# Block maxima of a windowed attention: 64 queries by 128 keys against 32 queries by 96 keys

### What is the reference?

```python
def _L0_attn_ref(x, w_qkv, w_out, b_out):          # x (4, 512, 128), H = 16 heads of 8, WINDOW = 64
    qkv = jnp.einsum('bsi,oi->bso', x, w_qkv)
    q, k, v = (heads(t) for t in jnp.split(qkv, 3, axis=-1))
    scores = jnp.einsum('bhqd,bhkd->bhqk', q, k) / jnp.sqrt(HD)
    allowed = (j <= i) & (i - j < WINDOW)
    attn = jax.nn.softmax(jnp.where(allowed, scores, -jnp.inf), axis=-1)
    ctx = jnp.einsum('bhqk,bhkd->bhqd', attn, v)
    return jnp.einsum('bso,po->bsp', ctx, w_out) + b_out
...
x = _layernorm(x + attention(x))
x = _layernorm(x + experts(x))                      # 2 of 8 experts per token, sums of both
```

### What was edited?

The maxima are found in blocks of 32 queries by 96 keys. A window has two such blocks, one per PSUM bank h. Four heads lie side by side on the partitions (`q_quarters`, 4 x 32 queries) and four along the columns (4 x 96 keys = 384). Each bank now holds all 16 heads of one block of queries, where it held 8 heads of both. So all maxima come from four slots of keys, which ScalarE makes; GpSimd's `key_slots` is gone. The mask is written only on the first and the last 32 of a block's 96 keys (256 columns), since the middle 32 are open to all; the first block of a sequence has the full mask of 384 columns. `spread_top` writes 4 x 64 columns on 64 partitions. The shift matmul becomes two of 256 columns, with different weights for the left and right half of the bank. ScalarE makes four `q_quarters` per unit, each of 256 columns, in place of two `q_halves`. Some constants are added at the start: `rep_b` on GpSimd, more parts of `shift_w` on VectorE.

```diff
+QB = 32
+BLOCK_KEYS = WINDOW + QB
...
-            def key_slots(u):
-                i = u[1] % 2
-                wait(eng, k_hi, ucount(u, 1, 1))
-
-                wait(eng, s_filled, ucount(u, 8, -8))
-                eng.tensor_tensor(k_slots[i][:, 4:8, :],
-                                  k_parts[:, 0, :].bitcast(F32).unsqueeze(1).to_broadcast([P, 4, KEYS]),
-                                  slot_col[:, 4:8].unsqueeze(2).to_broadcast([P, 4, KEYS]),
-                                  ALU.mult).then_inc(slots_high, 1)
...
-                for half in range(2):
-
-                    eng.activation(q_halves[i][:, :, half, :],
-                                   q_parts[:, 0, :].bitcast(F32).rearrange("p (w q) -> p w q", w=WIN),
-                                   ACT.Copy, scale=half_col[:, half:half + 1]).then_inc(halves_ready, 1)
+                for quarter in range(4):
+
+                    eng.activation(q_quarters[i][:, :, quarter, :],
+                                   q_parts[:, 0, :].bitcast(F32).rearrange("p (b q) -> p b q", q=QB),
+                                   ACT.Copy, scale=quarter_col[:, quarter:quarter + 1]).then_inc(quarters_ready, 1)
...
-                                  s_bank[h][:, :].rearrange("p (s k) -> p s k", s=4), AX_X,
+                                  s_bank[h][:, 0:4 * BLOCK_KEYS].rearrange("p (s k) -> p s k", s=4), AX_X,
...
-                eng.tensor_tensor(shift[a][half][r, :, :], top[a][r, :].unsqueeze(2).to_broadcast([64, 8, QT]),
-                                  delta[r, :].unsqueeze(1).to_broadcast([64, 8, QT]),
+                eng.tensor_tensor(shift[a][half][r, :, :].rearrange("p s (b q) -> p b s q", b=2),
+                                  top[a][r, :].rearrange("p (b s) -> p b s", b=2).unsqueeze(3).to_broadcast([64, 2, 4, QB]),
+                                  delta_block[r, :].unsqueeze(1).unsqueeze(1).to_broadcast([64, 2, 4, QB]),
...
-                    eng.matmul(s_bank[h][:, :], ident_b[:, :], mask_q[:, first:first + 1, :].to_broadcast([P, 4, P]),
-                               start=True, stop=False)
-                    eng.matmul(s_bank[h][:, :], q_halves[i][:, w, :, :],
-                               k_slots[i][:, 4 * h:4 * h + 4, QT * w:QT * w + P],
-                               start=False, stop=True).then_inc(s_filled, 1)
+                        edges = [x.rearrange("p s (e k) -> p s e k", k=QB)[:, :, 0:3:2, :]
+                                 for x in (scores, masks.unsqueeze(1).to_broadcast([P, 4, BLOCK_KEYS]))]
+                        eng.matmul(edges[0], rep_b[:, h, :, :].rearrange("p g q -> p (g q)"), edges[1],
+                                   start=True, stop=False, skip_group_check=True)
+                    eng.matmul(scores, q_quarters[i][:, 2 * w + h, :, :].rearrange("p g q -> p (g q)"),
+                               k_slots[i][:, :, at:at + BLOCK_KEYS],
+                               start=False, stop=True, skip_group_check=True).then_inc(s_filled, 1)
...
-                    eng.matmul(t_bank[h][:, :], shift_w[:, h, first, :], shift[a][h][:, :, :], start=False,
-                               stop=True, skip_group_check=True).then_inc(t_filled, 1)
+                    for l in range(2):
+                        ins = eng.matmul(t_bank[h][:, 256 * l:256 * l + 256], shift_w[:, h, l, first, :], shift[a][h][:, :, :],
+                                         start=False, stop=(l == 1), skip_group_check=True)
+                    ins.then_inc(t_filled, 1)
```

More of the change, by code:

```diff
@@ L153, in moe_layer_program @@
         k_parts = sb("k_parts", [P, 2, KEYS], F32R)
-        q_halves = [sb(f"q_halves{i}", [P, WIN, 2, QT], F32R) for i in range(2)]
-        k_slots = [sb(f"k_slots{i}", [P, 8, KEYS], F32R) for i in range(2)]
+        q_quarters = [sb(f"q_quarters{i}", [P, 2 * WIN, 4, QB], F32R) for i in range(2)]
+        k_slots = [sb(f"k_slots{i}", [P, 4, KEYS], F32R) for i in range(2)]
         q_stack = [sb(f"q_stack{i}", [P, 4, 4, UNIT], F32R) for i in range(2)]
@@ L159, in moe_layer_program @@
         top = [sb(f"top{a}", [P, 8]) for a in range(2)]
-        shift = [[sb(f"shift{a}{h}", [P, 8, QT], F32R) for h in range(2)] for a in range(2)]
+        shift = [[sb(f"shift{a}{h}", [P, 4, QT], F32R) for h in range(2)] for a in range(2)]
         probs = [[sb(f"probs{i}{a}", [P, HEADS * QT]) for a in range(2)] for i in range(2)]
@@ L585, in _ @@
             step(eng.tensor_copy(ident_b[:, :], ident[:, :]))
+            step(eng.memset(rep_b[:, :, :, :], 0.0))
+            for b in range(2):
+                r = slice(QB * b, QB * b + QB)
+                step(eng.tensor_copy(rep_b[r, b, :, :], ident_b[r, r].unsqueeze(1).to_broadcast([QB, 4, QB])))
             eng.nop().then_inc(masks_ready, 1)
@@ L777, in queries @@
                 wait(eng, q_lo, ucount(u, 1, 0))
-                wait(eng, halves_ready, ucount(u, 2, 0))
+                wait(eng, quarters_ready, ucount(u, 4, 0))
                 eng.activation(q_parts[:, 0, :], unit_bank[:, 0:UNIT], ACT.Copy, scale=SCALE).then_inc(q_hi, 1)
@@ L791, in keys @@
                 wait(eng, k_lo, ucount(u, 1, 0))
-                wait(eng, slots_high, ucount(u, 1, 0))
-                wait(eng, slots_low, ucount(u, 4, 0))
+                wait(eng, slots_ready, ucount(u, 4, 0))
                 eng.copy(k_parts[:, 0, :], unit_bank[:, 0:KEYS]).then_inc(k_hi, 1)
@@ L937, in beside_maxima @@
                     r, o = slice(64 * half, 64 * half + 64), slice(64 - 64 * half, 128 - 64 * half)
-                    eng.memset(shift_w[r, half, :, :].bitcast(F32), -1.0).then_inc(shift_const, 1)
-                    eng.tensor_copy(shift_w[o, half, :, :], mask_f[o, :, :]).then_inc(shift_const, 1)
+                    for l in range(2):
+                        for own in range(2):
+                            g = 64 * half + QB * (l if own else 1 - l)
+                            eng.memset(shift_w[g:g + QB, half, l, :, :].bitcast(F32), -1.0 if own else 0.0).then_inc(shift_const, 1)
+                    eng.tensor_copy(shift_w[o, half, :, :, :],
+                                    mask_f[o, :, :].unsqueeze(1).to_broadcast([64, 2, 2, P])).then_inc(shift_const, 1)
                     for a in range(2):
                         eng.tensor_copy(shift[a][half][o, :, :],
-                                        delta[o, :].unsqueeze(1).to_broadcast([64, 8, QT])).then_inc(shift_const, 1)
+                                        delta[o, :].unsqueeze(1).to_broadcast([64, 4, QT])).then_inc(shift_const, 1)
                 for i in range(2):
```

48 lines of the change are left out of this document (27 added, 21 removed).

### What did one profiled run look like?

How to read it: one execution, slowest core, us unless ns; L and a number is a source line. 1 busy time by engine, 2 the same in 40 slices (tenths; PEclk the granted TensorE clock), 3 DMA queues, 4 the chain that set the end, 5 groups by cost and what they waited for, 6 DMA issues and landing times.

```text
span 328.4 us, 7553 instructions
## 1 busy us (share of the span) xinstructions
PE 254.0 (77%) x1727; PEld 175.7 (53%) x1727; DVE 252.1 (77%) x707; ACT 148.1 (45%) x394; POOL 187.5 (57%) x292
## 2 busy tenths in 40 slices
PE   3486789799796979978758787799999999997000
PEld 1144566576565657656535554666677666675000
DVE  5699979999989999999674678577787777774091
ACT  3446365736555564654512563244443344433033
POOL 6849063777768777777765365224455555555251
PEclk9999799989799997999976999799999999999555
DMA  4643444476566677565623011221112111110432
GB/s 136 180 123 99 126 125 110 137 188 193 159 201 155 183 206 191 169 169 183 229 98 73 3 42 48 70 63 48 43 47 57 35 41 43 49 32 6 147 141 96
DMA packets 33987, 36.48 MB, mean 111 GB/s; under 512 B 4972, under 2 KB 30062, under 8 KB 33824
## 3 DMA queue, kind: packets, MB, share of 16 engines
q1 hardware_dynamic: 30864, 29.69, 31.9%
q0 software_dynamic: 2336, 4.37, 4.0%
q10 hardware_dynamic: 752, 2.03, 1.9%
HBM read 25.48 MB, written 11.05 MB: 111 GB/s over the span
## 4 chain that ended last, share of the span: by engine, by line
PE 43%; DVE 27%; issue 15%; DMA 5%; SPq 3%; ACT 3%; DVEq 2%; POOL 1%; ACTq 0%; POOLq 0%
PE bank L1541 9%; PE bank L1513 8%; DVE shift L960 6%; PE bank L1504 6%; DVE top L950 4%; PE bank L1339 2%; PE bank L1536 2%; PE bank L1341 2%; PE bank L1529 2%; PE bank L1358 2%; PE bank L1361 2%; PE bank L1375 2%; DMA w_up<-expert_out 1%; DMA expert_out<-probs,tile_x 1%; PE bank L1385 1%
## 5 line engine op out<-in xcount | busy, mean ns | idle before, releaser
L718 POOL DMA_INDIRECT expert_out<-probs,tile_x x39 | 40.5, 1039 | 58.0 <-DVE probs L1245 56.4
L816 ACT ACTIVATE probs<-bank 128x512 f32<-128x512 f32 x64 | 35.1, 595 | 52.8 <-PE bank L1361 52.8
L960 DVE TENSOR_TENSOR shift<-top,delta 64x512 fp32r<-64x512 f32 x64 | 48.2, 754 | 2.5 <-PE bank L1361 1.1
L667 POOL DMA_INDIRECT routed<-rows,place x32 | 34.3, 1073 | 21.8 <-issue 16.9
L950 DVE TENSOR_REDUCE top<-bank 128x4 f32<-128x512 f32 x64 | 42.0, 682 | 2.2 <-PE bank L1341 1.5
L1541 PE MATMUL bank<-w_up,x_unit 128*128 x78 | 42.3, 625 | 0.0
L1250 DVE TENSOR_TENSOR w_rows<-bank,b_up 128x512 f32<-128x512 f32 x39 | 26.9, 689 | 18.1 <-PE bank L1541 18.0
L1513 PE MATMUL bank<-w_gate,x_all 128*128 x156 | 40.3, 381 | 0.5 <-DVE v_aug L1236 0.5
L1504 PEld LDWEIGHTS bank<-w_down,xT 128*128 128x128 f32 x156 | 21.0, 193 | 32.2 <-issue 32.2
L1341 PE MATMUL bank<-k_slots,q_halves 128*128 128x512 f32 x64 | 37.5, 642 | 0.0
L889 ACT COPY x_unit<-bank 128x128 f32<-128x128 f32 x39 | 10.3, 264 | 53.8 <-PE bank L1521 53.8
(11 more groups left out here) (173 smaller groups left out, 563.9 us busy)
## 6 DMA issues: line engine op xcount, KB each, us to landing
k_stack<-k_scratch SPq DMA_DIRECT2D x28, 160.0 KB
q_stack<-q_scratch SPq DMA_DIRECT2D x62, 64.0 KB
tile_x<-routed SPq DMA_DIRECT2D x39, 65.0 KB, 1.8
k_scratch<-k_parts SPq DMA_DIRECT2D x7, 320.0 KB, 2.5
q_scratch<-q_parts SPq DMA_DIRECT2D x8, 256.0 KB, 2.2
w_up<-in_L_ffn_w_dram SPq DMA_DIRECT2D x16, 128.0 KB
w_gate<-in_L_ffn_wg_dram SPq DMA_DIRECT2D x8, 256.0 KB
b_up<-in_L_ffn_b_dram SPq DMA_DIRECT2D x2, 1024.0 KB
```

The source lines that it names most:

```text
L667: eng.indirect_dma_start(routed, bass.IndirectOffsetOnAxis(ap=place[i][:, k:k + 1], axis=0), rows[i][:, k, :], None, bounds_check=SPARE + ...
L718: eng.indirect_dma_start(expert_out, bass.IndirectOffsetOnAxis(ap=tile_x[i][:, P:P + 1].bitcast(I32), axis=0), y[i][:, :], None, bounds_ch ...
L816: eng.activation(probs[t[1] % 2][a][:, 512 * h:512 * h + 512], t_bank[h][:, :], ACT.Exp).then_inc(probs_ready, 1)
L960: eng.tensor_tensor(shift[a][half][r, :, :], top[a][r, :].unsqueeze(2).to_broadcast([64, 8, QT]), delta[r, :].unsqueeze(1).to_broadcast([6 ...
```

### How long did it take before?

| what | value |
|---|---|
| median of 3 runs | 330.24 us (330.13 to 331.91) |
| the profiled execution | 330.35 us, span of the core 328.4 us |
| busy in the span: PE, DVE, ACT, POOL | 77%, 77%, 45%, 57% |
| mean granted TensorE clock | 0.92 of full speed |
| first 57 us | constants, first units, first steps |
| 57 to 151 us | ten slots of the attention, all engines in their full pattern |
| 151 to about 172 us | last attention slots, table of tiles |
| 172 to 328 us | tiles of the experts' part and the last layer norm |

### Faster or slower?

The kernel now needs 3.6% less time.

| | before | after |
|---|---|---|
| median of 4 runs, us | 330.19 (328.99 to 331.91) | 318.72 (316.68 to 319.78) |
| ratio of after to before | | 0.9638, 95% interval 0.9597 to 0.9679 |
| profiled execution, us; span, us | 330.35; 328.4 | 318.13; 316.3 |
| busy in the span: PE, DVE, ACT, POOL | 77%, 77%, 45%, 57% | 76%, 69%, 48%, 50% |

The change makes the kernel 3.6% faster. Forecast were 319.8 us and a range of 313 to 325.5.

The account below looks back on a forecast made before the run. VectorE, held up by GpSimd's key slots, was taken as the bound. 330.35 - 7.4 (ten slots) - 1.4 (last three) - 2.4 (start) + 0.8 (clock) = 319.95, told as 319.8 us median; range 313 to 325.5.

Parts of the forecast that it names:

- What bounds: Ten attention slots: VectorE, 94% busy, is the bound; GpSimd's k_slots holds it up about 2.05 us in each even slot.
- VectorE's share: Attention slots: shorter reductions and spreads save 1.54 us, the hold-up 2.05; VectorE then needs 6.7 us odd, 6.8 even.
- TensorE's share: Attention slots: maxima cost 0.34 us less per window, shift matmuls 0.08 more per slot, added weight loads taken as hidden.
- The loop: TensorE's turn to ScalarE's o_raw and back: 8.7 us even, 8.6 odd; ten slots at 8.65 give -7.4 us.
- The last slots: Three slots to 164.25 us, set by GpSimd's 7.27 less some 0.3: 6.8 each, -1.4 us.
- The start: Start of the kernel: x_all and the first stacks come earlier; -2.4 us, ends 0 and -6.
- The clock: Attention: low-clock stretches of about 3.4 us land on the path, up to 1.7 us each; +0.8, ends 0 and +6.
- TensorE alone (307): Rival: ScalarE's chain hides, slots are TensorE's packed work, 7.3 us on average; total 307 us; chance 0.08.
- The stacks: Rival, a transfer or queue: stacks land later, slots stop at about 9.1 us, total 324.8 us; chance 0.17.
- Slower by the clock: Rival: low clock becomes usual in the loop; 336 us with ten more stretches, 380 with all at 1.2 GHz; chance 0.05.
- The rest: The part behind the slots, with no changed line after 172 us: forecast difference 0.

Follow-up runs that it names:

- Experiment 4: Kernel before the change, GpSimd's key slots cut to 16 of 320 columns from the third unit on, VectorE's instructions as long as before; 320.33 us.
- Experiment 3: Changed kernel plus an unused GpSimd multiplication of 1280 columns in even slots, where the key slots were made; 320.94 us.
- Experiment 7: Changed kernel with GpSimd's addition to x_all at the start cut into eight pieces of 256 columns; 316.96 us.
- experiment 2: Changed kernel with two of ScalarE's four key slots ahead of the second pair of exponentials in even slots; 319.8 us.
- 6: Changed kernel plus one more VectorE multiplication of 256 columns behind each spread_top; 322.81 us.
- experiment 1: Changed kernel with ScalarE's copy of o_raw ahead of the four q_quarters copies in odd slots; 312.99 us.
- 5: Changed kernel with two of the four q_quarters copies from the third unit on, the other two left stale; 315.42 us.
- 9: Changed kernel with o_raw ahead of the q_quarters copies and x_all's addition in eight pieces; 309.54 us.
- 8: Changed kernel with o_raw ahead of the q_quarters copies and two key slots ahead of the exponentials; 313.06 us.
- 10: Changed kernel with o_raw ahead of the q_quarters copies, two key slots ahead of the exponentials and x_all's addition in eight pieces; 309.34 us.

### Why was the prediction right, and where it was not?

**What bounds.** Right. Experiment 4 shows that the end of the hold-up alone brings 330.8 to 320.3 us. Experiment 3 shows that shorter VectorE work makes even the hold-up nearly harmless, 320.9 us. Either part takes VectorE from the bound or down to the level of the next one, so they don't add up: 10.5 and 9.9 us apart, each against its own runs of the kernel before, 11.5 together.

**VectorE's share.** Right. Reductions cost 549 ns (forecast 555), spreads 419 (427), and `chosen` 0.16 and 0.17 us. Pieces of 32 columns cost nothing extra.

**TensorE's share.** Right. Two matmuls of 256 columns with two weight loads run from 71.69 to 71.93, 0.24 us, as one of 512 did in 0.23. The estimate of 107 ns per load from the Trainium skill (TensorE: Matmul & The Clock Gate, LDWEIGHTS) isn't seen on the path: the profile has f32 loads of 188 ns on the average, and they lie beside matmuls.

**The loop.** Right in kind, and mis-sized in odd slots. Even slots take 8.65 to 8.73 us (forecast 8.7), the last of the ten 8.46. Their two pieces miss by as much as each other: 75.64 to 80.44 is 4.80 (forecast 5.01), 80.44 to 84.37 is 3.93 (forecast 3.7), so the sum is partly luck. Odd slots take 8.12 to 8.20, the last 7.95, where the text has "4.9 + 3.7 = 8.6". Its second piece is right, 71.93 to 75.64 = 3.71 us. The first is 67.46 to 71.93 = 4.47. "In the odd one some 0.3 us are a wait for GpSimd's rows" took out too little. From the turn to the transposes behind x1_T (L1303) TensorE took 2.12 us before, in the slot from 104.94, and takes 1.52 after, in that from 67.46, which is 0.6 less:

```profile
106.74 0.32 PE L1409 MATMUL bank<-ident,rows 128*128 128x128 f32 x1 [0.24 <-POOL rows L643]
107.06 0.41 PE L1303 MATMUL bank<-ident,x_unit 128*128 128x128 f32 x2
...
68.98 0.38 PE L1303 MATMUL bank<-ident,x_unit 128*128 128x128 f32 x2
```

The other 0.1 is mainly the added shift matmuls (0.08), which cost nothing. That is 0.4 us in four odd slots and 0.65 in the last, 2.4 us, nearly all of the 2.5 missed in this term. Here lay a bias: the piece was measured under VectorE's bound, and only half of what its wait cost was taken out.

**The last slots.** Too small. The step "GpSimd's 7.27 less some 0.3" set 6.8 us for each; they took 5.91, 6.82 and 6.12. That GpSimd bounds even one of them isn't shown: at the turns that end the second and the third TensorE waits 0.57 us for `o_raw`.

**The start.** Wrong. The step is "The next stack, though, waits for `split_keys`, which stays behind the same hold-up. I take the 2.4 us of slack". It moved `x_all` earlier, but kept its victim. Moved by 4.65 us, `x_all` held up the pair of spreads ahead of `split_keys`, as the key slots had done before, and `split_keys` did not move (27.92 against 27.86). So the gain of 2.4 did not come. That the term ended at +1.9 and not near 0 is mostly the clock of this one execution: 6.8 us at 0.50 from 39.3 to 46.1 us, between the first and the second turn, where the kernel before has none. Experiment 7 brings `split_keys` 2.5 us and the first turn 2.8 us earlier, so the hold-up is shown as the cause of the gain that stayed out.

**The clock.** The term of +0.8 was 0 in the loop of this execution, inside its ends 0 to +6. Its price per stretch held: 10.23 - 8.65 = 1.6 us against 1.7. With the start it is the main thing that varies between the profiled executions, and in the ten slots of experiment 2 it took back what the order gained. In the ten slots of experiments 2, 3, 6 and 7 there are seven low stretches, and each begins at most 1.1 us from the end of a TensorE wait of 1.48 to 1.79 us for `o_raw`. In those of experiments 1, 4, 5 and 9, whose longest wait is 1.13 us, there is none, and 8 and 10 have one each, beside a wait of 1.43 and 2.46 us for the stacks. But the change has five such waits (1.49 to 1.80) and no low stretch, so a wait of that length doesn't always bring one. What decides it stays open.

**The rivals.** TensorE alone (307) did not come, since `o_raw` is late in every odd slot. The stacks did not limit the ten slots of the change, but appeared as soon as experiment 1 shortened the loop, at a wait of 1.13 us. "Slower by the clock" did not come.

**The rest.** The 1.2 us after the last turn, in which no changed line runs, need no cause in the change: that part takes 163.5 to 165.5 us in the profiled executions of the ten experiments, 164.15 before and 162.97 after. It is luck that this execution lay at the short end.

**What stays open:** what sets off the low clock, and how often the start's race goes which way over more than the six executions above.

### What carries over to other kernels?

When the busiest engine is relieved, look for the closed loop behind it: start at a wait that is small but there (0.33 us for `o_raw`), add up both engines' pieces from one hand-over to the next, and charge every added instruction that stands in the queue ahead of the hand-over. An engine busy two thirds of the time can help set the pace, and moving the hand-over ahead of work that nobody waits for (one line of order, 1.6 us in each odd slot) was worth more here than halving the added work (0.7 us). When a long instruction moves in time, ask anew whom it holds up.

### What did the runs show of the hardware?

A GpSimd instruction that reads two SBUF operands holds up VectorE's operations with two SBUF operands until it ends, even an operation of 16 columns: 0.17 us become 2.23 to 2.45. The profile books it as VectorE's busy time, not as a wait. The Trainium skill (SBUF — State Buffer, Who interferes with whom) states this of a VectorE instruction with two SBUF inputs beside a GpSimd instruction that reads SBUF, and says that the order of issue decides who is blocked. The start agrees: 0.18 us ahead, `x_all` makes two spreads take 5.11 us, and 0.68 us behind them it leaves them at 0.87. Eight pieces of it hold them for 1.75. The recorded starts do not always tell who is first, though: in experiment 3 `chosen` is recorded 0.07 us ahead of GpSimd's instruction and is held up all the same, and in the kernel before it is so even at 0.57 us, in the timelines of VectorE and GpSimd:

```profile
119.64 2.95 DVE L1030 TENSOR_TENSOR chosen<-expert_iota,best_at 128x16 f32<-128x16 f32 x1
120.21 2.33 POOL L622 TENSOR_TENSOR k_slots<-k_parts,slot_col 128x1280 fp32r<-128x1280 f32 x1
```

The low clock comes in stretches of about 3.4 us that differ between executions of kernels with the same order in the loop. In the loop each costs up to 1.6 us of slot.
